# ScalarE takes every other third-phase copy, GpSimd adds x to pairs, and the last slots carry mixes and linear products

## The edit

ScalarE copies the third of the four phases too in the odd groups, and VectorE in the even ones. At the start TensorE's warm-up transposes stand together ahead of the tap transposes, and the context transposes behind these; VectorE's copy of the third phase of group 0 stands behind the tap copies, and the context columns behind the first phase copies. The first operation of the early table moves into the step that reads the same ranks. An empty slot no longer waits for its list's transpose. Behind slots 67, 68 and 69 stand the linear product of group 0, the mix of group 2 with its sums, and the linear product of group 1. In the third phase GpSimd does the first of the two additions of y, into a ring of eight buffers and not four, and the row sums of a group stand on TensorE ahead of the linear product of the group before.

```diff
--- before.py
+++ after.py
@@ -218,7 +218,7 @@
         least_n = phases[:, 0, :, :].rearrange("p s l -> p (s l)")[:, 0:BLOCKS * E].rearrange("p (j e) -> p j e", e=E)
         pairs_first = words[:, :, :].bitcast(F32).rearrange("p (a k) n -> p a k n", k=2)
 
-        y_t = we[:, 0, :, :]
+        y_t = we[:, 0:2, :, :].rearrange("p e q n -> p (e q) n")
         found = we[:, 2:6, :, :].rearrange("p e q n -> p (e q) n").rearrange("p (g k) n -> p g k n", k=2)
         high = sb("high", [P, 2, L], F32R)
         low = sb("low", [P, 2, L], F32R)
@@ -353,7 +353,7 @@
 
         def y_of(g):
 
-            return htok[:, g, :] if g < PRIMED else y_t[:, g % U, :]
+            return htok[:, g, :] if g < PRIMED else y_t[:, g % FR, :]
 
         def pick_taps(copy, phases_of, taps_ready):
 
@@ -558,6 +558,13 @@
                         wait(pool, y_ready, g - 1)
                         pool.dma_start(pairs_first[:, g % 2, :, :], pairs_g[g]).then_inc(first_in[g], 16)
 
+            for a in range(PRIMED, NG):
+                pool.wait_ge(x3_in[a % XR], ring_count(a, a % U, XR))
+                pool.wait_ge(pairs_in[a % FR], (a - PRIMED) // FR * 16 + 16)
+                pool.wait_ge(y_ready, a)
+                wait(pool, out_ready, a - FR + 1)
+                pool.tensor_tensor(y_of(a), xt[:, a % XR, :], found[:, a % FR, 0, :], ALU.add).then_inc(ya_ready, 1)
+
 
         @block.scalar
         def _(act):
@@ -584,6 +591,8 @@
                     ja = (j + 2) % U
                     wait(act, x_in[ja], ring_count(a, ja, XR))
                     wait(act, conv_done, a - 1)
+                    if ja % 2 == 1:
+                        split_phase(act.copy, 2, ja, j % 2)
                     split_phase(act.copy, 3, ja, j % 2).then_inc(act_split, 1)
                 b = g - 2
                 if live(b, NG):
@@ -710,21 +719,24 @@
                 wait(dve, x_in[ja], ring_count(a, ja, XR))
                 wait(dve, conv_done, a - 1)
                 split_phase(dve.tensor_copy, 0, ja, ja % 2)
-                split_phase(dve.tensor_copy, 1, ja, ja % 2)
+                ins = split_phase(dve.tensor_copy, 1, ja, ja % 2)
+                if ja % 2 == 1:
+                    ins.then_inc(dve_split, 1)
 
             def split_third(ja):
 
-                split_phase(dve.tensor_copy, 2, ja, ja % 2).then_inc(dve_split, 1)
+                if ja % 2 == 0:
+                    split_phase(dve.tensor_copy, 2, ja, ja % 2).then_inc(dve_split, 1)
 
             dve.memset(wfull[:, :, :], 0.0).then_inc(wfull_zero, 1)
 
             dve.wait_ge(convw_in, 16 * (C // CG))
             pick_taps(dve.tensor_copy, range(PH // 2), dve_taps)
             split_x(0, 0)
-            split_third(0)
             for t in range(SHIFTS):
                 dve.wait_ge(wT_done, t + 1)
                 dve.tensor_copy(wconv[:, t, :, :].rearrange("k p o -> k (p o)"), ps_w[t][:, 0:P]).then_inc(wconv_ready, 1)
+            split_third(0)
             dve.wait_ge(condT_done, 2)
             dve.tensor_copy(condT[:, :], ps_misc[:, 0:N]).then_inc(condT_ready, 1)
             dve.tensor_copy(cwT[:, :, :], ps_misc[:, N:N + C].rearrange("k (a c) -> k a c", a=1).to_broadcast((P, SUB, C))).then_inc(condT_ready, 1)
@@ -836,10 +848,10 @@
                 if live(g, NG):
 
                     wait(dve, conv_done, g + 1)
+                if live(g + 2, NG):
+                    split_x(g + 2, (j + 2) % U)
                 if isinstance(g, int) and g == 0:
                     context_columns()
-                if live(g + 2, NG):
-                    split_x(g + 2, (j + 2) % U)
                 if live(a, NG):
 
                     wait(dve, tok_done, a + 1)
@@ -850,6 +862,8 @@
                     wait(dve, rank_done, b + 1)
                     dve.tensor_tensor(picked[:, :, :], masks[:, :, :],
                                       ps_rank[:, 0:E].rearrange("p (a e) -> p a e", a=1).to_broadcast((P, 2, E)), ALU.mult).then_inc(picked_ready, 1)
+                if isinstance(g, int) and b == counted - 1:
+                    early_op(dve.tensor_scalar(tint[:, :], ps_rank[:, E:2 * E], 0.0, None, ALU.add))
                 if live(a, NG):
                     wait(dve, partial_ready, a + 1)
                     if isinstance(g, int) and a == 0:
@@ -895,9 +909,6 @@
 
             def early_table(step):
 
-                if step == 0:
-                    dve.wait_ge(rank_done, counted)
-                    early_op(dve.tensor_scalar(tint[:, :], ps_rank[:, E:2 * E], 0.0, None, ALU.add))
                 if step == 1:
                     early_wait()
                     early_op(dve.tensor_scalar(tshift[:, :], tint[:, :], 7, None, ALU.logical_shift_right))
@@ -1055,18 +1066,12 @@
 
             def step3(g, j):
                 a, b, c, d = g + 2, g + 1, g - 1, g - 2
-                ja, jb, jd = (j + 2) % U, (j + 1) % U, (j - 2) % U
+                jb, jd = (j + 1) % U, (j - 2) % U
                 if live(d, NG):
 
                     wait(dve, biased_done, d + 1)
                     wait(dve, out_out[jd % 2], (d - jd % 2) * 8)
                     dve.tensor_tensor(orow[:, jd % 2, :], ps_lin[jd][:, :], y_of(d), ALU.add).then_inc(out_ready, 1)
-                if PRIMED <= a < NG:
-
-                    wait(dve, x3_in[ja], ring_count(a, ja, XR))
-                    wait(dve, pairs_in[a % FR], (a - PRIMED) // FR * 16 + 16)
-                    wait(dve, out_ready, a - 3)
-                    dve.tensor_tensor(y_t[:, ja, :], xt[:, ja, :], found[:, a % FR, 0, :], ALU.add).then_inc(ya_ready, 1)
                 if live(c, NG):
 
                     wait(dve, lin_done, c + 1)
@@ -1075,7 +1080,7 @@
                 if PRIMED <= a < NG:
                     wait(dve, ya_ready, a + 1)
                     wait(dve, terms_done, a - FR + 1)
-                    dve.scalar_tensor_tensor(y_t[:, ja, :], y_t[:, ja, :], 1.0, found[:, a % FR, 1, :], ALU.mult, ALU.add,
+                    dve.scalar_tensor_tensor(y_of(a), y_of(a), 1.0, found[:, a % FR, 1, :], ALU.mult, ALU.add,
                                              accum_out=ysum[:, a % FR:a % FR + 1]).then_inc(y_ready, 1)
                 if live(g, NG):
 
@@ -1121,11 +1126,7 @@
                     pe.transpose(bank[0][:, 0:P], ident[:, :], ident[:, :])
 
             pe.wait_ge(ident_ready, 2)
-            warm_up(WARM_START)
-            pe.wait_ge(cond_in, 32)
-            pe.transpose(ps_misc[:, 0:N], cond_sb[:, :], ident[:, :]).then_inc(condT_done, 1)
-            pe.transpose(ps_misc[:, N:N + C], cw_sb[:, :], ident[0:C, 0:C]).then_inc(condT_done, 1)
-            warm_up(WARM_START // 2)
+            warm_up(3 * WARM_START)
             for t in range(SHIFTS):
                 pe.wait_ge(dve_taps, t + 1)
                 pe.wait_ge(act_taps, t + 1)
@@ -1133,7 +1134,10 @@
                     mm = pe.transpose(ps_w[t][:, p * C:(p + 1) * C],
                                       wsel[:, t * PH + p, :, :].rearrange("o q i -> o (q i)"), ident[0:C, 0:C])
                 mm.then_inc(wT_done, 1)
-            warm_up(WARM_START)
+            pe.wait_ge(cond_in, 32)
+            pe.transpose(ps_misc[:, 0:N], cond_sb[:, :], ident[:, :]).then_inc(condT_done, 1)
+            pe.transpose(ps_misc[:, N:N + C], cw_sb[:, :], ident[0:C, 0:C]).then_inc(condT_done, 1)
+            warm_up(WARM_START // 2)
 
             def context_products():
 
@@ -1244,7 +1248,6 @@
                     with pe.Else():
 
                         pe.wait_ge(exp_done, s)
-                        pe.wait_ge(lT_ready, s + 1)
                         pe.sem_inc(exp_done, 1)
                 else:
                     product(s, j)
@@ -1286,26 +1289,29 @@
                 pe.matmul(ps_terms[a % 2][0:RS, 0:P], ysum[:, a % FR:a % FR + 1].to_broadcast((P, RS)),
                           mix_bd[:, a, :], start=True, stop=True).then_inc(terms_done, 1)
 
+            def linear(g, j):
+
+                wait(pe, high_ready, g + 1)
+                wait(pe, out_ready, g - 3)
+                if g == 2:
+                    pe.wait_ge(sum_ready, NT)
+                for q in range(PH):
+                    pe.matmul(ps_lin[j][:, :], high[:, j % 2, q * P:(q + 1) * P], wq[:, q, :],
+                              start=(q == 0), stop=False, skip_group_check=True)
+                wait(pe, low_ready, g + 1)
+                for q in range(PH):
+                    mm = pe.matmul(ps_lin[j][:, :], low[:, j % 2, q * P:(q + 1) * P], wq[:, q, :],
+                                   start=False, stop=(q == PH - 1), skip_group_check=True)
+                mm.then_inc(lin_done, 1)
+
             def step3(g, j):
                 a = g + 1
-                if 2 <= a < NG:
+                if PRIMED <= a < NG:
                     mix_group(a)
-                if live(g, NG):
-
-                    wait(pe, high_ready, g + 1)
-                    wait(pe, out_ready, g - 3)
-                    if g == 2:
-                        pe.wait_ge(sum_ready, NT)
```

(24 more changed lines are left out.)

## The program it belongs to

```
h   = conv1d(x, 9 taps, 4 groups) + context(cond) + bias        # per channel
top = top_k(h @ W_gate + b_gate, 2)                              # 2 of 8 experts for each row
x1  = x + mean over the 2 experts of relu(h @ W_e + b_e)
att = softmax(MLP(cond)); mix = sum_k att_k * weight_k           # a 32x32 mix for each sample
m   = mix @ x1 + att @ bias_k
out = x1 + m @ dequant(int4 weights, scales, zeros) + bias
```

## The kernel as it stood

| what | value |
|---|---|
| time, median of 3 runs | 510.94 us (510.05 to 511.37) |
| the profiled execution's own time | 509.02 us |
| its span | 507.3 us |
| TensorE busy | 489.4 us (96%) |
| VectorE busy | 352.1 us (69%) |
| ScalarE busy | 164.7 us (32%) |
| GpSimd busy | 165.4 us (33%) |
| 40 to 60 us (first phase): VectorE, ScalarE busy of 20 us | 17.13, 13.89 us |
| ScalarE's phase copy, 32 x 512, mean (line 373) | 1122 ns |
| VectorE's phase copy, 32 x 512, mean (line 373) | 667 ns |
| 400 to 450 us (third phase): TensorE, VectorE busy of 50 us | 50.00, 47.38 us |
| mixes of groups 4 to 31: start of first, start of last (line 1279) | 397.63, 496.15 us |
| TensorE's wait for the early table in the first phase (line 1179) | 0.7 us |

### One profiled run, no edit

How to read it: one execution, slowest core, us unless ns; L and a number is a source line. 1 busy time by engine, 2 the same in 40 slices (tenths; PEclk the granted TensorE clock), 3 DMA queues, 4 the chain that set the end, 5 groups by cost and what they waited for, 6 DMA issues and landing times. The chain is left out here.

```text
span 507.3 us, 10035 instructions
## 1 busy us (share of the span) xinstructions
PE 489.4 (96%) x2329; PEld 320.8 (63%) x2330; DVE 352.1 (69%) x992; ACT 164.7 (32%) x309; POOL 165.4 (33%) x181
## 2 busy tenths in 40 slices
PE   5999999999999999999999999999997999999996
PEld 4999999999854444444444444444445777777674
DVE  5988888989848557654444435444355899999996
ACT  4376766767621111111111111111123222222220
POOL 8255455665537323332322332332224000000000
PEclk9999999999999999999999999999997999999998
DMA  6599998987866875776756566565565788888852
GB/s 174 167 322 298 284 275 290 294 302 241 258 178 206 233 217 129 197 207 175 187 153 200 153 165 179 166 184 153 146 166 188 257 299 283 286 284 288 286 175 105
DMA packets 90049, 110.94 MB, mean 219 GB/s; under 512 B 25198, under 2 KB 61726, under 8 KB 88980
## 3 DMA queue, kind: packets, MB, share of 16 engines
q1 hardware_dynamic: 71808, 69.14, 48.6%
q0 software_dynamic: 11664, 36.24, 19.8%
q10 hardware_dynamic: 6536, 5.09, 3.8%
HBM read 65.44 MB, written 46.51 MB: 221 GB/s over the span
## 5 line engine op out<-in xcount | busy, mean ns | idle before, releaser
L1233 PE MATMUL bank<-we,lT 128*128 x536 | 232.4, 594 | 1.5 <-DVE ring_a L964 1.5
L1233 PEld LDWEIGHTS bank<-we,lT 128*128 128x128 f32 x536 | 101.1, 190 | 128.2 <-issue 127.9
L550 POOL DMA_INDIRECT pairs_d<-ring_b,pair_i x71 | 71.5, 1007 | 157.5 <-DVE pair_i L953 103.1
L964 DVE TENSOR_TENSOR ring_a<-bank,be_bc 128x512 f32<-128x512 f32 x71 | 48.9, 690 | 100.4 <-PE bank L1233 50.6
L639 ACT ACTIVATE ring_b<-ring_a 128x512 f32<-128x512 f32 x71 | 44.7, 630 | 193.6 <-DVE ring_a L964 181.1
L533 POOL DMA_INDIRECT lists_d<-token_list,row_i x64 | 73.4, 1147 | 67.5 <-ACT token_list L605 46.6
L1207 PE MATMUL bank<-wconv,phases 128*128 128x128 f32 x768 | 93.1, 279 | 0.0
L1207 PEld LDWEIGHTS bank<-wconv,phases 128*128 128x128 f32 x768 | 90.4, 195 | 0.2 <-issue 0.2
L373 DVE COPY phases<-xt 32x512 f32<-32x512 f32 x96 | 64.1, 667 | 2.7 <-PE bank L1207 0.4
L950 DVE STREAM_TRANSPOSE lT<-xt 128x512 f32<-128x512 f32 x67 | 47.0, 701 | 8.8 <-DMA keys<-lists_d 8.3
L1300 PE MATMUL bank<-wq,high 128*128 128x512 f32 x128 | 38.4, 422 | 3.5 <-PEq L1248 3.5
(11 more groups left out here) (204 smaller groups left out, 371.7 us busy)
## 6 DMA issues: line engine op xcount, KB each, us to landing
xt<-lists_d SPq DMA_DIRECT2D x268, 64.0 KB
xt<-in_x SPq DMA_DIRECT2D x60, 256.0 KB, 3.8
we<-pairs_d SPq DMA_DIRECT2D x28, 512.0 KB, 4.6
we<-in_L_ffn_W_e SPq DMA_DIRECT2D x8, 1024.0 KB
out<-orow_list SPq DMA_DIRECT2D x32, 256.0 KB, 2.8
lists_d<-orow_list SPq DMA_DIRECT2D x8, 257.0 KB
be_bc<-in_L_ffn_b_e ACTq DMA_DIRECT2D x4, 512.0 KB
words<-pairs_d POOLq DMA_DIRECT2D x4, 512.0 KB, 5.3
```

Of the source, the lines that this page charges most:

```text
L550: pool.indirect_dma_start(pairs_d, bass.IndirectOffsetOnAxis(ap=pair_i[:, s % DR:s % DR + 1], axis=0), ring_b[:, s % U, :], None, bounds_c ...
L964: dve.tensor_tensor(ring_a[:, j % 2, :], ps_exp[j % 2][:, :], be_bc[:, bass.ds(expert, 1), :].rearrange("p a n -> p (a n)"), ALU.add).then ...
L1233: mm = pe.matmul(ps_exp[j % 2][:, :], lT[:, j, p * P:(p + 1) * P], we[:, bass.ds(expert, 1), p, :].rearrange("m a n -> m (a n)"), start=(p ...
```

## A guess before measuring

The prediction took TensorE to set the order in all three stretches touched, with VectorE close behind. Its terms, 3.5 + 2 + 2.5 - 0.3 = 7.7 us won, gave 503.3 us, range 499.0 to 509.0 us.

## Timing with the edit

Change in run time: -1.6%.

The changed kernel took 500.44 us in the median of four runs (499.68 to 503.35), beside 510.5 us for the kernel before (four runs). The medians differ by 10.1 us. The ratio on record is 0.9843, with a 95% interval of 0.9803 to 0.9882: 1.2 to 2.0% faster. The profiled execution took 499.68 us, with a span of 497.8 us.

The account below looks back on a forecast made before the run.

Parts of the forecast that it names:

- the three places of the gain: Third phase, end of the slots and start, claimed to win 3.5, 2 and 2.5 us.
- the term for the end of the slots: End of the slots: linear products and mixes fill TensorE's 3.54 us gap; worth up to 5 us, counted as 2 us.
- The third phase: Mixes of groups 4 to 31: with VectorE relieved, TensorE's own 3.52 us period instead of 3.65 on average, 3.5 us won.
- VectorE works without a gap: Third phase: VectorE is always busy, 3.66 us a group, 0.69 us of it the add that goes to GpSimd.
- the charge: End of the slots: last slot reported later, next pairs' load perhaps 1.5 us later, GpSimd's add delaying the mix; 2 us counted.
- GpSimd's part of the charge: End of the slots: GpSimd's add lengthens its way to the mix; no size of its own.
- The start and the first phase: Start: first convolution about 1.5 us sooner and faster, 2.5 us won; first phase: 1 us charged against 0.7 us given back.
- a loss of 0.3: First phase: 1 us charged for gate products waiting now and then, against 0.7 us from the early table's wait.
- ScalarE's longer step in the first phase: First phase: steps 1.12 us longer in every other group, 1 us charged; at worst 11 us lost, 514 us; slower 0.07.
- feared up to 0.7 us in each of sixteen groups: First phase: longer ScalarE steps and the scatter's landing hold TensorE, 11 us lost, kernel 514 us; chance of slower 0.07.

## Afterwards

### Why the prediction was right, and where its terms were not

The kernel was forecast at 503.3 us (499.0 to 509.0; 510.94 - 7.7 is 503.2) and took 500.44. The direction and the three places of the gain were right. In the third phase only a part of the cause was named, the term for the end of the slots was too small, and at the start a step of the mechanism was missing.

**The third phase: the size was right, the cause only in part.** The forecast was 3.5 us: VectorE, at 3.66 us a group without a gap, was the limit, and with one of its additions moved to GpSimd it would leave TensorE its own 3.52 us. Measured are 3.13 us, and groups of 3.53 us with VectorE idle for 0.59 us of each. VectorE was the limit, as forecast. But with the addition put back on VectorE alone the kernel took 501.41 us, and the mixes of groups 4 to 31 took 95.91 us against 95.39. With the old ring of four buffers for y put back as well they took 99.67 us and the kernel 506.88 us. TensorE's new order of products was in place in both. So "VectorE works without a gap" was the step that failed. In the kernel before, the addition stood 0.81 us behind the output ahead of it, where such operations follow each other at 0.61 us: it had to see that output finished, since it wrote into the buffer that the output read. These 0.2 us of each group were VectorE waiting for itself. The ring of eight takes them away and is enough without GpSimd: 3.66 - 0.20 = 3.46 us is below TensorE's 3.53, which is why only 0.12 us of each group are won and not 0.2. GpSimd's addition without the longer ring was not tried, nor the longer ring with TensorE's old order, so it stays open whether the first would have been enough too, and whether the second would be.

**The end of the slots: the mechanism was right, the term too small.** Linear products and mixes were put among the last slots, four of which are empty, to fill a gap of 3.54 us on TensorE. The term was put at 2 us: up to 5 for the gap and the slow products behind it, counted down because the last slot would be reported later, the next pairs loaded later, and GpSimd's addition would lengthen the way to the mix. It gave 3.88 us. Without the filling the kernel took 503.51 us, with TensorE idle for 3.42 us again; with an empty slot's wait for its list's transpose put back and the filling kept it took 500.8 us. That settles the gap: it is the time in which TensorE's sequencer passes the empty slots, whether or not they wait for a transpose. The sequencer's own rows for the semaphore step that ends each empty slot, the load of the slot's entry from the table, and the branch, in the kernel before (the duration's least, median and most, in ns, and the first and last start):

```profile
L1248 PEldq EVENT_SEMAPHORE  x4: 51/51/51, 382.7 to 386.0; - x4
L1241 PEldq TENSOR_LOAD <-tab x7: 297/302/308, 365.5 to 385.1; - x7
L1242 PEldq COMPARE_BRANCH  x10: 65/169/343, 366.2 to 385.8; - x10
```

The first empty slot's step comes right behind the last full slot, which ended at 382.61 us, as its load and branch ran ahead; the other three follow in 3.3 us, 1.1 us each. This is also why the charge was wrong. The products run while the sequencer passes the slots, so the report came no later: the first load of pairs was issued 3.51 us after the last full slot before the change (386.12 - 382.61) and 3.53 us after it (383.81 - 380.28). GpSimd's part of the charge did not show either: with the addition on VectorE the stretch took 11.02 us, against 11.14 us.

The clock is the other part. The granted clock in the changed kernel, in stretches of 2 us from 384 to 388 us (columns: stretch, its length, TensorE's busy time and its matmuls, clock, DMA share, GB/s):

```profile
384.00:386.00 2.00, 2.00 (x11) 1.00 0.69 242
386.00:388.00 2.00, 0.98 (x9) 1.00 1.03 410
```

And with the slots unfilled, from 382 to 390 us:

```profile
382.00:384.00 2.00, 0.00 (x0) 1.00 0.11 41
384.00:386.00 2.00, 1.52 (x5) 0.74 0.52 109
386.00:388.00 2.00, 2.00 (x7) 0.50 1.03 416
388.00:390.00 2.00, 2.00 (x13) 0.91 1.04 395
```

Behind the 3.42 us of idle time the clock is at half, the lower of its two levels (1.2 and 2.4 GHz), and the high products, the low products and the mix take 1.66, 1.91 and 1.40 us where they take 1.18, 1.10 and 1.05 in the changed kernel. The Trainium skill, "TensorE: Matmul & The Clock Gate", section "What's actually happening", says that the throttled clock is the default and activity releases it; this case's trace agrees, with 0.50 behind the idle stretch and 0.91 in the stretch of steady work after it.

The filling won 2.83 us of the 3.88 (13.97 against 11.14 us). The other microsecond lies in the kernel before itself: with neither the filling nor the dropped wait, but all the rest of the change, the stretch took 14.00 us against its 15.02, with nearly the same gap (3.42 and 3.54 us). The two products and the mix behind the gap, with the next high product, took 7.18 us in the kernel before (2.05, 1.91, 1.91 and 1.31) and 6.17 us with neither edit (1.36, 1.91, 1.71 and 1.19). The clock came back later in the kernel before, where the first product started at 386.14 us:

```profile
386.00:388.00 2.00, 1.85 (x5) 0.50 0.79 154
388.00:390.00 2.00, 2.00 (x7) 0.50 1.01 411
390.00:392.00 2.00, 2.00 (x11) 0.61 1.05 401
```

Why it did is not shown. It differs between executions: the runs of the kernel before took 510.5 to 511.6 us at a mean granted clock of 0.984 to 0.987, and all but one of the six at 0.996 took 506.3 to 507.7 us. So a part of the 10 us may be the clock's, in the executions that were compared.

**The start and the first phase: 2.5 us and a loss of 0.3 forecast, 1.71 us measured by the last gate products, and less in other executions.** An earlier and denser start was to begin the first convolution about 1.5 us sooner and run it faster. In the profiled execution it began 2.62 us sooner and took 2.92 us instead of 4.72, more than was expected. The speed was luck: in five other profiled executions with the same start it took 3.8 to 4.5 us, and the granted clock was at half in the meantime (with the addition put back on VectorE, 0.50 from 10 to 12 us). Those five were only 0.3 to 1.3 us ahead of the kernel before at the last gate products. The step that missed is that the rest would follow: the second convolution waited 2.85 us for a phase copy, and by the first gate products 1.44 us of the gain were left. The copy had started in time. VectorE's row of that copy and GpSimd's row, in the changed kernel:

```profile
10.63 5.57 DVE L373 COPY phases<-xt 32x512 f32<-32x512 f32 x1
```

```profile
12.31 3.53 POOL L524 MEMSET mix_bd<- 128x4096 f32 x1
```

A copy that takes 0.61 us elsewhere took 5.57 us and ended some 0.35 us after GpSimd's memset. The kernel before has the same hold: a copy that started at 11.24 us took 4.99 us and ended as far behind the memset. So the hold ended at 16.2 us in both, however early the work ahead of it began. In the five runs with the slow first convolution the copy that ran into the memset was one for a later group; it took 2.6 to 3.1 us and again ended as far behind the memset. There TensorE idled 1.4 to 2.0 us ahead of the third convolution, which began at 19.96 to 20.52 us, against 20.30 in the changed kernel. That the memset held the copy is argued from these rows; the memset was not moved to show it. The Trainium skill, "SBUF — State Buffer", section "Who interferes with whom", says that a VectorE instruction in a two-port mode, which a copy can enter, contends with GpSimd, and that whoever issues first gets the shared port pair for the whole instruction while the other blocks fully. The end of the copy agrees with that. Its start does not: it stands 1.7 us ahead of the memset, while GpSimd issued DMAs, so by that order the copy should have finished first. No run shows in which mode the copy ran.

**ScalarE's longer step in the first phase: no cost is shown.** ScalarE copies the third phase too in every other group. The forecast charged 1 us for it, against 0.7 us won back elsewhere, and feared up to 0.7 us in each of sixteen groups. TensorE's timeline of the changed kernel shows the two kinds of group, and the wait of the longer one:

```profile
43.05 1.17 PE L1198 MATMUL bank<-wg,lT 128*128 128x136 f32 x8
...
47.14 1.17 PE L1198 MATMUL bank<-wg,lT 128*128 128x136 f32 x8 [0.18 <-ACT token_list L614]
...
50.97 1.17 PE L1198 MATMUL bank<-wg,lT 128*128 128x136 f32 x8
```

Gate products come 4.1 and 3.8 us apart in turn, and the long groups wait up to 0.2 us for ScalarE. With all third-phase copies back on VectorE the phase's gate products took 123.14 us from first to last, against 123.36: the average stayed, as far as the spread between executions lets one see.

In sum, the main causes of the 10 us are two waits that a share of busy time cannot show: 3.9 us at the end of the slots, where TensorE's sequencer passed empty slots with nothing queued and the clock was at half behind the idle time (2.8 of them are shown by leaving the slots unfilled), and 3.1 us in the third phase, where VectorE waited 0.2 us for itself in each group, a wait that the longer ring of buffers is enough to take away. Another 1.7 us come from the start and the first phase in the executions compared, 0.3 to 1.3 us in five others, and 0.6 us from the slots themselves, which no run took apart.

### What to carry to other kernels

On an engine that looks gapless, compare the spacing of equal operations: one that starts 0.2 us late behind its neighbour may be waiting for that neighbour's result, and a longer ring of buffers can be worth as much as moving the work to another engine. Put ready matmuls between branches that may skip work, so that the sequencer's passage is hidden and the clock does not fall. Before moving work ahead at the start, look for what the neighbour engines do in that stretch, as the gain may end at the next copy that is held, and read the start from several executions, since the clock there differs between them.

### What the runs showed of the hardware

- With nothing queued TensorE's sequencer took 1.1 us for an empty slot, and a run of four, the first of which had been looked up ahead, left TensorE idle for 3.42 us. Of the 1.1 us the load of the table's value took 0.30 us, the register operation behind it 0.15 us, and the compare and branch 0.21 us, 0.34 us in the first of the three slots. The Trainium skill, "Advanced Engine Details and Errata", section "Control Flow Timing", gives about 108 ns for a compare and branch; the measured 0.21 to 0.34 us decide here.
- An operation that writes what the operation right ahead of it on VectorE reads, and so waits for its semaphore, starts 0.20 us later than one that does not (0.81 against 0.61 us).
- GpSimd adds two 128 x 512 tensors in 1.29 us, VectorE in 0.69 us. The one large operation of VectorE that ran beside such an addition (at 443.40 us) still took 0.69 us.
